# Admitting adding scatters by one number instead of one per earlier tile, in a decoder block with a mixture of experts

### What is the reference?

```python
def _L0_ffn_ref(x, Wg, W1, W2, W3):
    xf = x.reshape(-1, D)                       # 4096 tokens, D = 256
    logits = xf @ Wg.T
    probs = jax.nn.softmax(logits, axis=-1)
    topw, topi = jax.lax.top_k(probs, K)        # K = 2
    topw = topw / topw.sum(axis=-1, keepdims=True)
    gates = (jax.nn.one_hot(topi, E, dtype=xf.dtype) * topw[..., None]).sum(axis=1)
    out = jnp.zeros_like(xf)
    for e in range(E):                          # E = 16
        h = jax.nn.silu(xf @ W1[e]) * (xf @ W3[e])
        out = out + gates[:, e:e + 1] * (h @ W2[e])
    return out.reshape(Bb, Ss, D)
...
x = x + _L0_ffn_ref(_layernorm(x, axis=-1), L0_ffn_Wg, L0_ffn_W1, L0_ffn_W2, L0_ffn_W3)
```

### What does the change do?

`added_need` keeps one number per tile instead of two. The flag that enters it is the larger of the two `meeting` flags, so a tile that meets either of the two in front waits for both as far as they lie in the same round of eight as tile s - 1. Where tile s - 2 lies in the round before (tile 1 of each round), it is waited for in every case. SyncE reads one number per tile instead of two.

```diff
-        added_need = sb("added_need", [1, ADDING - 1, SLOT_TILES], I32)
+        added_need = sb("added_need", [1, SLOT_TILES], I32)
...
                     early = isinstance(s, int) and s < ADDING
                     near = range(1, (min(s, ADDING - 1) if early else ADDING - 1) + 1)
-                    needs = [number(added_need[0:1, k - 1, bass.ds(s, 1)], 16) for k in near]
+                    need = number(added_need[0:1, bass.ds(s, 1)], 16) if near else None
                     if not early:
                         v = (u - ADDING) % GB
                         hold(sp, scattered[v], rows_added(s - ADDING, v))
-                    for k, need in zip(near, needs):
-                        hold(sp, scattered[(u - k) % GB], need)
+                    for k in near:
+                        v = (u - k) % GB
+                        same_round = (u - 1) // GB == (u - k) // GB
+                        hold(sp, scattered[v], need if same_round else rows_added(s - k, v))
                 sp.sem_inc(may_add)
...
             def numbers_of_tiles():
-                for k in range(1, ADDING):
-                    last = dve.scalar_tensor_tensor(added_need[:, k - 1, k:], meeting[:, k - 1, k:], 16.0,
-                                                    round_of[:, 0:SLOT_TILES - k], ALU.mult, ALU.add)
-                last.then_inc(ranges_ready, 1)
+                for k in range(2, ADDING):
+                    then(dve.tensor_tensor(meeting[:, 0, k:], meeting[:, 0, k:], meeting[:, k - 1, k:], ALU.max))
+                dve.scalar_tensor_tensor(added_need[:, 1:], meeting[:, 0, 1:], 16.0, round_of[:, 0:SLOT_TILES - 1],
+                                         ALU.mult, ALU.add).then_inc(ranges_ready, 1)
```

### What does the profiler show before the change?

One profiled execution on the slowest core, in us unless ns is written; L12 is line 12 of the kernel. 1 busy time (PEld: TensorE's weight loads), 2 busy tenths in 40 slices (PEclk: granted clock), 3 DMA queues, 4 the chain that ended last, 5 costly groups with the idle time before them and its releaser, 6 DMA issues.

```text
span 849.8 us, 21026 instructions
## 1 busy us (share of the span) xinstructions
PE 812.2 (96%) x5961; PEld 764.9 (90%) x5962; DVE 611.0 (72%) x1722; ACT 433.5 (51%) x1184; POOL 396.5 (47%) x567
## 2 busy tenths in 40 slices
PE   8999999999999999999999999999988999999990
PEld 8889999999999999999999999999986899999990
DVE  4537788788888878888787888888666566666660
ACT  5244726446372654637264463726342476766760
POOL 3340332444435244443524444352445367677776
PEclk9889999999999999999999999999999999999996
DMA  8547792827557382755738275573499467777760
GB/s 261 207 135 261 258 306 68 300 82 270 179 177 268 125 299 83 267 186 177 269 115 301 81 269 183 177 273 110 178 428 341 120 112 123 124 122 124 122 102 6
DMA packets 105673, 161.19 MB, mean 190 GB/s; under 512 B 10672, under 2 KB 69616, under 8 KB 104752
## 3 DMA queue, kind: packets, MB, share of 16 engines
q1 hardware_dynamic: 79616, 115.62, 40.8%
q0 software_dynamic: 15792, 35.17, 16.9%
q10 hardware_dynamic: 10224, 9.89, 4.3%
HBM read 50.14 MB, written 112.47 MB: 191 GB/s over the span
## 4 chain that ended last, share of the span: by engine, by line
PE 63%; DVE 16%; issue 9%; POOL 4%; DMA 3%; ACT 3%; SPq 1%; POOLq 1%; DVEq 0%; ACTq 0%
PE ps L795 54%; PE ps L806 3%; PE ps L1028 3%; DVE stat L1465 3%; DVE y L1476 3%; POOL out L786 2%; PE ps L1133 2%; PE ps L1155 1%; DMA out<-narrow,sidx 1%; DVE xn L1476 1%; DVE X L1590 1%; DVE y L1756 1%; DVE mv L1469 1%; POOL rstd L607 1%; DVE nmax L1599 1%
## 5 line engine op out<-in xcount | busy, mean ns | idle before, releaser
L786 POOL DMA_INDIRECT out<-narrow,sidx x79 | 122.4, 1550 | 56.4 <-DVE sidx L1854 19.6
L795 PE MATMUL ps<-w_hi,fT_hi 128*128 128x256 f32 x256 | 79.6, 311 | 1.1 <-DVE fT_lo L1483 1.1
L1483 DVE TENSOR_TENSOR fT_lo<-relu_v,fT_hi 128x512 fp32r<-128x512 f32 x64 | 57.2, 894 | 31.1 <-ACT relu_v L1281 31.1
L1206 ACT ACTIVATE xn3T<-ps 128x512 f32<-128x512 f32 x17 | 10.2, 597 | 136.1 <-issue 107.8
L1267 ACT ACTIVATE phi<-ps,nmax 128x128 f32<-128x128 f32 x256 | 73.0, 376 | 6.1 <-DVE nmax L1599 6.0
L795 PE MATMUL ps<-w_lo,fT_hi 128*128 128x256 f32 x256 | 72.2, 282 | 0.0
L795 PE MATMUL ps<-w_hi,fT_lo 128*128 128x256 f32 x256 | 72.2, 282 | 0.0
L605 POOL TENSOR_TENSOR veps<-mv,eps_ln 128x2 f32<-128x2 f32 x48 | 10.9, 227 | 126.5 <-DVE mv L1469 125.6
L795 PE MATMUL ps<-hT_hi,w_hi 128*128 128x256 f32 x256 | 67.0, 283 | 0.8 <-ACT hT_hi L1206 0.8
L1281 ACT ACTIVATE relu_v<-ps,b_sb 128x256 f32<-128x256 f32 x128 | 67.2, 525 | 0.0
L795 PE MATMUL ps<-hT_hi,w_lo 128*128 128x256 f32 x256 | 66.9, 283 | 0.0
(11 more groups left out here) (299 smaller groups left out, 2791.5 us busy)
## 6 DMA issues: line engine op xcount, KB each, us to landing
expert_rows<-zero_rows SPq DMA_DIRECT2D x16, 4352.0 KB, 15.9
narrow<-expert_rows ACTq DMA_DIRECT2D x71, 136.0 KB
expert_up_hi<-X SPq DMA_DIRECT2D x16, 352.0 KB, 2.8
e_lo<-expert_up_lo POOLq DMA_DIRECT2D x2, 2816.0 KB, 12.8
e_hi<-expert_up_hi POOLq DMA_DIRECT2D x2, 2816.0 KB, 22.0
part_raw<-in_E SPq DMA_DIRECT2D x30, 176.0 KB
expert_up_lo<-part_raw SPq DMA_DIRECT2D x15, 352.0 KB, 3.1
X<-in_x SPq DMA_DIRECT2D x16, 256.0 KB
```

The costliest lines, as they stand in the source:

```text
L786: pool.indirect_dma_start(out_rows, bass.IndirectOffsetOnAxis(sidx[:, u:u + 1], 0), yg[:, u, :], None, bounds_check=NT * P - 1, oob_is_err ...
L795: return pe.matmul(out_, lhsT, rhs, start=start, stop=stop)
L1206: return act.activation(out_, in_, ACT.Copy)
L1483: dve.tensor_tensor(dst, whole, hi.bitcast(F32), ALU.subtract).then_inc(done, 1)
```

### What were the times without the change?

| | us |
|---|---|
| median of 3 runs | 852.4 |
| profiled execution, its own time | 851.6 |
| its span in the trace | 849.8 |
| PE busy | 812.2 (96%) |
| DVE busy | 611.0 (72%) |
| ACT busy | 433.5 (51%) |
| POOL busy | 396.5 (47%) |
| 79 adding scatters, busy on POOL | 122.4 (1550 ns each) |
| idle on POOL just ahead of them | 56.4 |

### What was expected?

It took POOL's adding scatters, not PE, to set the end: 852.4 us plus 11 for the merged number plus 2.5 for tile 1 of each round, about 866. It predicted 865 us, range 853 to 876.

### What happened to the run time?

Slower: a run takes 0.99% more time than it did.

The changed kernel took 860.7 us (median of 13 runs, 854.7 to 866.8) against 852.4 us (median of 13 runs, 847.0 to 855.5): a ratio of 1.0099, 95% interval 1.0072 to 1.0127, so it is slower by about 8.4 us. Its profiled execution took 858.15 us, with a span of 856.4 us.

A forecast was written before the change was run, and what follows sets the result against it.

The forecast's parts named there:

- 7 tiles of 1.6 us: Late POOL scatters: about 7 tiles waiting for tile s - 2 would also wait for s - 1, 1.6 us each, 11 us.
- a misread gap: POOL's 1.47 us gap before the scatter of 762.83 us, taken as a true wait for the second last tile.
- the read less "gives nothing": SyncE: the number read less lies ahead of its waits, so it was put at no gain.
- the strongest way to the other side: SyncE's two reads pace scatters; one less gives 0.15 us on 64 tiles, 845 us with few meeting tiles; faster 0.12.
- The unconditional wait: Tile 1 of a round always waits for its second last: 0.3 us on each of 8, 2.5 us.

### Why the time rose by about 1% and not by 1.5%

The forecast was 865 us, slower, from a sum of +13.5 us on 852.4. The direction was right, and the time, 860.7 us, lay inside the range. But of the three parts of the change one was put at nothing and missed, one came out right in sum by luck, and one was put at about half.

**The main cause, as forecast, is the merged flag.** A tile whose token range meets that of the second last tile only (tiles 3, 4, 21, 22 and 45 do) now also waits until the scatter of the last one has landed. With the flags merged and nothing else changed, the kernel took 1.40% more (864.0 us, +11.9 us). In the changed kernel the scatter of tile 20 lands 3.87 us after its start, and tile 21 starts 4.88 us after it where the distance was 2.24. POOL's chain of scatters sets the end, so such delays reach it.

**The forecast put this term at 11 us as 7 tiles of 1.6 us; it is 5 tiles of 2.3 us** (distances ahead of the five tiles 13.08 us before, 24.71 after). That 7 x 1.6 comes close to the measured 11.6 is luck: the count was too high and the price too low. The count came from SyncE's 8 waits and a misread gap. Of the 8 waits only four, ahead of tiles 4, 21, 22 and 45, were of this kind. The 3.03 us distance between the scatters of 759.80 and 762.83 us was taken for a real wait for the second last tile. By its place among the 79 the scatter of 762.83 is tile 39, whose range meets neither neighbour. SyncE had admitted it at 761.2 us, after waits that all passed at once, and POOL still started it only 1.6 us later, where 0.8 us was enough for tiles 21 to 23. With one read and exact waits the same tile still stood 2.88 us behind its neighbour (tiles 38 and 39 there: start, length, what, idle before and its releaser), so the gap had nothing to do with the numbers:

```profile
757.62 1.55 POOL L788 DMA_INDIRECT out<-narrow,sidx  x1 [0.30 <-issue]
760.50 1.55 POOL L788 DMA_INDIRECT out<-narrow,sidx  x1 [1.33 <-SPq L562]
```

The gap lies on POOL's own queue, and what makes it is open. Tile 39 is the last of a loop body, but the loop's branch alone does not explain it: tiles 23, 55 and 71, the last of the other three bodies, stood only 2.15 to 2.22 us behind in the kernel before. The real meeting tiles could have been had from the routing, without a guess from gaps. The price per tile was too low: a tile that starts late gets the full path of landing, SyncE's step and POOL's start (3.87 + 0.14 + 0.87 us), and little comes back.

**The failed step is that the read less "gives nothing".** The forecast argued that SyncE's reads lie ahead of its waits. They do, but SyncE seldom had to wait: 8 times, 10.2 us in all, over 79 tiles. Its reads, register work and semaphore steps took about 2.0 us a tile (nine admissions from 740.9 to 757.1 us, with one wait of 0.6 us among them), so SyncE, not POOL, paced the scatters, while POOL can start one every 1.85 us. POOL was busy for 33.1 of the 45 us from 740 to 785 us, or 74%, where a start every 1.85 us would make it 84%. The exact waits with one packed read took 0.86% less than before (845.1 us, -7.3 us), and putting the second read back into the changed kernel cost about the same again (+15.8 us over before instead of +8.4). The sign was there to be read before: POOL's distances in the loop alternated between 1.85 and about 2.2 us, though seven tiles of finished work lay in its queue when PE ended, and in the last seven tiles, which read no number of their own, they were all 1.85 us. Tiles 71 to 74 of the kernel before (start, length, what, idle before):

```profile
829.94 1.55 POOL L786 DMA_INDIRECT out<-narrow,sidx  x1 [0.60 <-issue]
831.80 1.55 POOL L786 DMA_INDIRECT out<-narrow,sidx  x1 [0.30 <-SPq L560]
833.65 1.55 POOL L786 DMA_INDIRECT out<-narrow,sidx  x1 [0.30 <-issue]
835.50 1.55 POOL L786 DMA_INDIRECT out<-narrow,sidx  x1 [0.30 <-issue]
```

An engine that has work queued and yet does not run at its own speed has another limiter. The forecast named this mechanism as the strongest way to the other side, and its price of 0.15 us on 64 tiles (9.6 us) was close; it was held for an alternative where it was a term of the sum.

**The unconditional wait was put at 2.5 us and is about twice that in the changed kernel.** The distances ahead of tile 1 of the eight rounds rose from 16.09 to 23.83 us, or about 1.0 us each against 0.3 forecast. Alone with two reads the wait cost 3.5 us, alone with one read 5.8 us; these two times differ by less than their noise, but the distances show the growth: ahead of the eight tiles they rose by 5.4 us with two reads and by 8.4 with one. The forecast had the tile start 4.9 us after its second last, which is about right (tile 25: 4.78 us), but took 4.01 us as where it would stand anyway. With one read less two tiles follow in 2 x 1.85 = 3.7 us, so more of a landing near 3.9 us and of the 1.0 us behind it is left to wait for.

The parts add up within the noise. As microseconds over the kernel before, by the ratios, a difference between two of them known to about 3.5 us:

| waits | two reads | one read |
|---|---|---|
| exact | 0 | -7.3 |
| unconditional wait of tile 1 | +3.5 | -1.5 |
| merged flags | +11.9 | +3.4 |
| both (right: the changed kernel) | +15.8 | +8.4 |

Down each column the merged flags cost 9.9 to 12.3 us and the unconditional wait 3.5 to 5.8; across each row the read less is worth 5.0 to 8.5. So the changed kernel is about 7.3 us saved, some 10 us lost to five tiles, and some 5 to 6 us lost to eight.

What the read can give has a floor: with one read and exact waits the queue ahead of POOL was worked off by tile 70, and from there on PE's 2.0 us a tile set the pace; only one scatter started after PE's last product. The ordinary loop tiles stood 1.93 us apart and not 1.85 already while the queue lasted, so that rest is not PE's; its cause stays open. By the reference's routing only 71 of the 79 tiles hold rows. The last eight scatters add nothing, yet each but the last holds up the next for 1.85 us in the kernel before.

The Trainium skill, page "Perfetto Trace Analysis", section "Summary: the profiler window per engine type", states that the profiled time of a software DMA, issued by GpSimd, ends with the writing of its descriptors, and that the data's movement is not in it. The trace agrees: such a scatter shows 1.55 us on POOL, and those of tiles 20 to 22 in the changed kernel land 3.85 to 4.19 us after their start. A wait for a neighbour's scatter must be priced by the landing, not by the 1.55 us.

### What carries over to other kernels?

An instruction stream that only reads numbers and passes semaphores on can be the pacer of a stage: look at its period per item, and if the engine behind it has work queued and still does not run at its own speed, count the small stream's reads. Pack what it reads into one word rather than merging the conditions themselves: merging kept the read's gain of about 7 us but turned five short waits into full landings for 10 us or more. To price a stricter wait, count the items on which it bites from the data, and charge the full latency of what is waited for less the distance already there.

### What did the runs show of the hardware?

That a read of one number is this dear I had not expected. Between 740 and 785 us of the kernel before, the load itself took 275 ns in the median, 361 on the mean and up to 561 ns. A group of register operations of about 150 ns, a shorter one of about 46 and a check of the bounds of 18 ns went with each. Together the instructions of one read took 0.58 us on the mean, and those of two reads 1.16 of the 2.0 us that SyncE took for a tile.

The Trainium skill, page "DMA: Bandwidth & Descriptors", section "Latency and other measured facts", gives a floor of about 600 ns for a `tensor_load`. The load's own interval in this trace is shorter, 242 to 561 ns, and only load and register work together come to that figure.

An indirect DMA with an add occupied POOL for 1.55 us and could be repeated every 1.85 us; its 128 rows had landed 3.7 to 4.2 us after its start in most cases.
